# Row-maximum and coefficient transposes issued with 128 stationary columns

## The diff under test

`max_parts` is widened from 32 to 128 columns; the added 96 are set to zero once at the start. `mT` transposes all 128 columns into 128 partitions of the bank; the copy behind it still takes the first 32. `coefT` transposes two tiles of 64 columns at once, two transposes in place of four; the result holds experts of even tiles in partitions 0 to 63 and of odd tiles in 64 to 127, in 256 columns in place of 512. ScalarE copies 128 x 256 in place of 64 x 512. The store to DRAM is issued as two DMAs, one for each half of the partitions, with pieces of 128 tokens, and the waits on it count two DMAs. The layout in DRAM is as before.

```diff
--- before.py
+++ after.py
@@ -257,7 +257,7 @@
         v_sb = sb("v_sb", [P, 2, NT, VPAD])
         max_out = sb("max_out", [P, 2, S], BF16)
         row_max = sb("row_max", [P, 2, HG, NT])
-        max_parts = sb("max_parts", [P, MAX_PARTS, HG * NT], BF16)
+        max_parts = sb("max_parts", [P, P // (HG * NT), HG * NT], BF16)
         max_rows = sb("max_rows", [MAX_PARTS * HG * NT, P], BF16)
         probs = sb("probs", [P, HG, HEAD_COLS])
         ev = sb("ev", [P, S])
@@ -272,7 +272,7 @@
         x1 = sb("x1", [P, 2, NT, D])
 
         x1T = sb("x1T", [P, S])
-        coef_T = x1T[0:E, :]
+        coef_T = x1T[:, 0:S // 2]
         th = sb("th", [P, NT, E])
         sfc = sb("sfc", [P, NT * E])
         pair_hi = sb("pair_hi", [P, NT * NG * 4])
@@ -458,9 +458,12 @@
                             .then_inc(maxrows_in[i], 16)
                     if kind == "coefT":
                         after(sp, seg, ob_free, BANK_O, task)
-                        sp.dma_start(coef_dram[par], coef_T[:, :]).then_inc(coef_stored, 16)
+                        for t in range(2):
+                            sp.dma_start(coef_dram[par].rearrange("e (k t q) -> t e k q", t=2, q=P)[t],
+                                         coef_T[t * E:(t + 1) * E, :].rearrange("e (k q) -> e k q", q=P))\
+                                .then_inc(coef_stored, 16)
                     if kind == "c":
-                        after(sp, seg, coef_stored, ("coefT",), ("coefT", n, 0), 16)
+                        after(sp, seg, coef_stored, ("coefT",), ("coefT", n, 0), 16 * 2)
 
                         before = ("h", n, 2 * i - 2) if i >= 2 else ("h", n - 1, UNITS - 3 + 2 * i)
                         after(sp, seg, h_done, ("h",), before)
@@ -537,7 +540,7 @@
                         mm.then_inc(sm_full, 1)
                     if kind == "mT":
                         after(pe, seg, maxparts_done, ("mT",), task)
-                        pe.transpose(sm[0:MAX_PARTS * HG * NT, 0:P // 2].bitcast(BF16),
+                        pe.transpose(sm[:, 0:P // 2].bitcast(BF16),
                                      max_parts[:, :, :].rearrange("p a b -> p (a b)"), id_bf[:, :])\
                             .then_inc(sm_full, 1)
                     if kind == "st":
@@ -583,8 +586,9 @@
                         mm.then_inc(ob_full, 1)
                     if kind == "coefT":
                         after(pe, seg, coef_done, ("coefT",), task)
-                        for t in range(NT):
-                            mm = pe.transpose(ob[0:E, t * P:(t + 1) * P], chosen[:, t, :], id_sb[:, :])
+                        for tt in range(NT // 2):
+                            mm = pe.transpose(ob[:, tt * P:(tt + 1) * P],
+                                              chosen[:, 2 * tt:2 * tt + 2, :].rearrange("p t e -> p (t e)"), id_sb[:, :])
                         mm.then_inc(ob_full, 1)
                     if kind == "g":
                         bank_free(pe, seg, a_done, ("g",), task)
@@ -657,7 +661,7 @@
                     if kind == "x1T":
                         after(act, seg, ob_full, BANK_O, task)
 
-                        after(act, seg, coef_stored, ("coefT",), ("coefT", n - 1, 0), 16)
+                        after(act, seg, coef_stored, ("coefT",), ("coefT", n - 1, 0), 16 * 2)
                         act.activation(x1T[:, :], ob[:, :], ACT.Copy)
 
                         after(act, seg, u_full, ("u",), ("u", n - 2, UNITS - 1))
@@ -668,7 +672,7 @@
                                        scale=0.5).then_inc(ob_free, 1)
                     if kind == "coefT":
                         after(act, seg, ob_full, BANK_O, task)
-                        act.activation(coef_T[:, :], ob[0:E, :], ACT.Copy).then_inc(ob_free, 1)
+                        act.activation(coef_T[:, :], ob[:, 0:S // 2], ACT.Copy).then_inc(ob_free, 1)
                     if kind == "g":
                         after(act, seg, g_full, ("g",), task)
 
@@ -756,6 +760,7 @@
 
             dve.memset(filler[:, :], 1.0).then_inc(filler_done, 1)
             dve.memset(q_stack[64:STACK, :, :], 0.0).then_inc(const_done, 1)
+            dve.memset(max_parts[:, MAX_PARTS:, :], 0.0)
             dve.memset(half_power[:, :], -0.5).then_inc(const_done, 1)
             dve.memset(gs[:, :, NG:NG + TOPG], -BIG)
             dve.memset(g_keep[:, :, TOPG:8], -BIG)
```

## The program it belongs to

```python
q, k, v = split_heads(x @ Wq.T), split_heads(x @ Wk.T), split_heads(x @ Wv.T)
scores = where(causal, q @ k.T * head_size ** -0.5, -inf)
x = layernorm(x + (softmax(scores) @ v) @ Wo.T)
scores = sigmoid(x @ router_w.T)              # (T, 64)
sfc = scores + e_bias
# the best 4 of 8 groups by the sum of their two best, then the best 8 experts
w = scores[topk_idx] / (sum + 1e-20) * 2.5
coef = zeros((T, 64)).at[token, topk_idx].add(w)
h = silu(x @ Wg[e]) * (x @ Wu[e]) * coef[:, e]
x = layernorm(x + sum_e(h @ Wd[e]) + shared(x))
```

## Baseline

| what | value |
|---|---|
| median of three runs | 1000.0 us |
| profiled execution, span | 1000.2 us |
| PE busy | 951.2 us (95%) |
| DVE, POOL, ACT busy | 763.3, 621.4, 463.2 us |
| chain that ended last | PE 69%, DVE 19%, issue 4%, DMA 3%, ACT 3%, POOL 2% |
| transposes of maxima, L540 | 32, with 32 stationary columns, median 229 ns, weight loads 92 ns |
| transposes of coefficients, L587 | 32 (4 for each of 8 sequences), with 64 stationary columns, median 272 ns, weight loads 110 ns |
| PE waits before L540 for DVE | 5.3 us in 7 waits |
| POOL waits for the load of `coef_b` | 34.0 us in 7 waits |

### Its profile

One profiled execution on the slowest core, in us unless ns is written; L12 is line 12 of the kernel. 1 busy time (PEld: TensorE's weight loads), 2 busy tenths in 40 slices (PEclk: granted clock), 3 DMA queues, 4 the chain that ended last, 5 costly groups with the idle time before them and its releaser, 6 DMA issues.

```text
span 1000.2 us, 16087 instructions
## 1 busy us (share of the span) xinstructions
PE 951.2 (95%) x5014; PEld 579.0 (58%) x5014; DVE 763.3 (76%) x2374; ACT 463.2 (46%) x882; POOL 621.4 (62%) x666
## 2 busy tenths in 40 slices
PE   5799989999999999999999999999999999998996
PEld 2344556666566655665666655666566656655563
DVE  4666767789967997789967997789967986587555
ACT  2344445454454545455454544454454545433332
POOL 1532127766676657766676657775677667775784
PEclk8699999999999999999999999999999999999999
DMA  8441135322633344322623344322633332322331
GB/s 292 148 153 51 35 117 162 126 97 82 214 97 120 103 152 153 121 93 83 216 98 117 116 146 154 119 86 88 218 95 112 109 104 85 109 93 83 107 120 54
DMA packets 62532, 120.65 MB, mean 121 GB/s; under 512 B 6512, under 2 KB 34032, under 8 KB 62064
## 3 DMA queue, kind: packets, MB, share of 16 engines
q1 hardware_dynamic: 62448, 119.62, 37.0%
HBM read 97.32 MB, written 22.02 MB: 119 GB/s over the span
## 4 chain that ended last, share of the span: by engine, by line
PE 69%; DVE 19%; issue 4%; DMA 3%; ACT 3%; POOL 2%; SPq 0%; POOLq 0%; DVEq 0%
PE acc L617 9%; PE st L552 6%; PE ob L564 6%; PE sm L534 6%; PE pu L493 5%; PE pg L493 5%; PE pg L494 5%; PE pg L495 5%; PE pu L494 5%; PE pu L495 5%; DVE max_out L919 4%; DVE hid L987 3%; PE acc L489 3%; PE acc L607 3%; DVE hid L978 3%
## 5 line engine op out<-in xcount | busy, mean ns | idle before, releaser
L731 POOL TENSOR_TENSOR hid<-hid,coef_b 128x512 f32<-128x512 f32 x255 | 328.6, 1289 | 161.3 <-DVE hid L987 126.4
L680 ACT ACTIVATE hid<-pg 128x512 f32<-128x512 f32 x264 | 157.8, 598 | 341.9 <-PE pg L495 341.3
L919 DVE CUSTOM_DVE_ANT_0 max_out<-sm,causal_sb 128x128 bf16<-128x128 f32 (+3 forms) x512 | 236.9, 484 | 102.5 <-PE sm L534 101.3
L978 DVE SCALAR_TENSOR_TENSOR hid<-hid,pg 128x512 f32<-128x512 f32 x264 | 180.3, 683 | 96.1 <-ACT hid L680 96.1
L735 POOL TENSOR_TENSOR hid_lo<-hid,hid_hi 128x512 fp32r<-128x512 f32 x127 | 163.2, 1285 | 80.5 <-ACT hid_hi L687 79.3
L652 ACT ACTIVATE probs<-st 128x512 f32<-128x512 f32 (+1 forms) x384 | 187.5, 525 | 31.8 <-PE st L552 30.0
L987 DVE TENSOR_TENSOR hid<-hid,pu 128x512 f32<-128x512 f32 x256 | 174.4, 681 | 9.4 <-PE pu L495 5.2
L534 PE MATMUL sm<-k_stack,q_stack 72*128 72x128 bf16 (+3 forms) x512 | 138.0, 310 | 14.2 <-DMA k_stack<-k_rows_dram 10.9
L717 POOL TENSOR_SCALAR_AFFINE_SELECT probs<-probs 128x256 f32<-128x256 f32 x256 | 102.6, 426 | 75.5 <-ACT probs L652 75.5
L493 PE MATMUL pg<-x_hi,wg_hi 128*128 128x512 f32 x256 | 143.2, 559 | 1.5 <-DVE hid L978 1.3
L493 PE MATMUL pu<-x_hi,wu_hi 128*128 128x512 f32 x256 | 124.6, 487 | 6.9 <-DVE hid L987 6.7
(11 more groups left out here) (133 smaller groups left out, 1251.8 us busy)
## 6 DMA issues: line engine op xcount, KB each, us to landing
coef_b<-coef_dram SPq DMA_DIRECT2D x128, 512.0 KB, 3.9
q_rows_dram<-qk_parts SPq DMA_DIRECT2D x24, 384.0 KB, 3.3
k_rows_dram<-qk_parts SPq DMA_DIRECT2D x24, 384.0 KB, 3.7
q_stack<-q_rows_dram SPq DMA_DIRECT2D x64, 144.0 KB
k_stack<-k_rows_dram SPq DMA_DIRECT2D x64, 144.0 KB
xT_sb<-in_xT SPq DMA_DIRECT2D x8, 256.0 KB, 4.1
y<-in_x SPq DMA_DIRECT2D x8, 256.0 KB, 4.3
out<-out_sb SPq DMA_DIRECT2D x8, 256.0 KB, 2.7
```

Of the source, the lines that this page charges most:

```text
L731: pool.tensor_tensor(hid[:, i % 3, :], hid[:, i % 3, :], coef_b[:, half % 2, j, :], ALU.mult)\
L919: last = dve.tensor_tensor_reduce(out=max_out[:, seg.nth(BANK_SM, task) % 2, col:col + wide], in0=sm_of(seg, task)[:, col:col + wide], in1 ...
L978: dve.scalar_tensor_tensor(hid[:, i % 3, :], hid[:, i % 3, :], 1.0, pg[:, :], ALU.add, ALU.mult).then_inc(a_done, 1)
```

## A guess before measuring

TensorE was taken to set the pace. Maxima (3.8 us) and coefficients (1.3 us) take 5.1 us off it; some 75% reaches the end, less 0.3 for the store: 3.5 us, so 996.5 us, range 991.5 to 1001.5.

## On the chip

Run time stayed within half a per cent, down by 0.33%.

Over 20 runs each, the changed kernel took 997.57 us (median; 995.25 to 1000.38) and the kernel before 1000.89 us (998.73 to 1005.0). The ratio is 0.9967, with a 95% interval from 0.9958 to 0.9975: the kernel is 3.3 us faster. The profiled execution of after has a span of 998.3 us, against 1000.2 us before.

A forecast was written before the change was run, and what follows sets the result against it.

The forecast's parts named there:

- the maxima: At the 32 transposes of maxima: 128 columns instead of 32 save 0.15 us at 25 of them, 3.8 us.
- the coefficients' part: At the coefficients: fewer transposes save 1.3 us of TensorE over eight sequences; the two-DMA store loses about 0.3 us once.
- TensorE sets the pace: Where the change acts: TensorE is busy 95% of the span, so some 75% of its savings reach the end.
- What the price is: At the transpose of maxima: the narrow 32-column load isn't hidden under the matmul before; hiding it saves 0.1 to 0.19 us.
- The transposes of coefficients: At each sequence's coefficients: two transposes take half of four's 0.33 us, saving 0.16 us times 8, 1.3 us.
- The store: At the coefficients' store: second DMA issued 0.5 us later; only the last of seven GpSimd waits reaches TensorE, 0.3 us lost.
- the way that the forecast named to the other side: Maxima give nothing, narrow load being free; second store delays all eight sequences 0.5 us, 4 against 1.3 saved: 1002.7 us.

## Afterwards

### Why the prediction held in sum, and which step failed

The forecast was 996.5 us against 1000.0, 3.5 us less. Measured were 997.57 us against 1000.89, 3.3 us less (ratio 0.9967, interval 0.9958 to 0.9975). The sum held although one of its terms was far off. By the middle values the maxima gave 3.5 us where the forecast had 2.8 (75% of 3.8), and the coefficients' part lost 0.7 us where it had a gain of 0.7; that the errors nearly cancel is luck.

**TensorE sets the pace: right.** It is busy for 95% of the span before and after. The forecast let 75% of what TensorE saves arrive at the end; of the 3.4 us saved at the maxima that is 2.6 us. The maxima alone measured 3.5 us by their ratio, with an interval from 2.1 to 4.9, so nearly all of it arrived by the middle, but 75% isn't excluded.

**The wider transposes of maxima are the main cause of the gain.** The forecast was that the transpose with 32 columns pays for being narrow, and that a wider one saves 0.15 us at 25 of 32. With only the maxima widened the kernel took 997.03 us against 1001.03 us (ratio 0.9965, interval 0.9951 to 0.9979), within the intervals as much as the whole change brings. The traces show 0.18 us saved (0.483 to 0.303 us from the gate product before the transpose to the matmul behind it) at 19 transposes, 3.4 us. The other 13 save little or nothing, since waits decide their times: seven stand in the first part, where fill products surround them, and six start 1.01 us after the product before in both kernels. So the count was too high and the size too low, and these nearly cancel (3.8 us forecast off TensorE, 3.4 measured); the share that arrives was by the middle too low.

**What the price is was named wrongly.** The forecast said that a narrow weight load isn't hidden. It isn't: it starts 0.32 us behind the start of the product before. But the load takes 92 ns with 32 columns and 95 ns with 128, the 128-column load isn't hidden either (it starts 0.23 us behind that product's start), and the price stands on both sides of the transpose: 0.32 us instead of 0.24 ahead of it and 0.16 instead of 0.07 behind it. With 64 columns the time around it was 0.50 us and the kernel took 1000.98 us against 1000.94; with 96 columns it was 0.29 us and the kernel took 995.77 us against 1001.03. So it depends on whether the transpose has more than 64 columns, as the products around it have. The Trainium skill, page TensorEngine Tiling (Array Packing), section Tiling Modes, offers divisions of the array by 32, 64 or 128 columns and says that changing the mode drains TensorE. If the number of stationary columns picks the division, 32 and 64 columns pay on the way in and out, and 96 and 128 do not. The four bf16 widths here agree; the fp32 transposes of coefficients with 64 columns paid no such price, so the change of the division as the cause is argued and not shown.

**The transposes of coefficients: about the right size.** Forecast were 0.16 us at eight sequences. The traces show 0.22 us at seven: four transposes in 0.44 us up to the start of the next matmul became two in 0.22 us. In the first sequence a wait behind them hides it.

**The store: this step failed.** The forecast was that of GpSimd's seven waits for coefficients only the last reaches TensorE, so that the second store costs 0.3 us once. With nothing changed but the store split in two the kernel took 1004.67 us against 1001.03 (ratio 1.0044, interval 1.0028 to 1.0059). With one unsplit store that is only issued behind another small one it took 1005.28 us against 1000.94 (ratio 1.0041, interval 1.0029 to 1.0054). So neither the split nor the small pieces are needed for the cost. What the two kernels share is a second DMA and coefficients that arrive later: counted from the first transpose of coefficients, GpSimd's multiplication starts 0.71 us later with the split and 0.64 us later with the small store (means of its seven waits, one trace each), and this costs some 4 us over the kernel. Of the 0.64 us, 0.28 are the later issue and 0.36 are a load that takes longer to land, and why it does stays open, as no run delays the store without a second DMA. In the trace with the small store each of the six stretches from one sequence's transposes of coefficients to the next one's is longer than before, by 0.43 to 1.11 us, 4.2 us in sum. Behind the last transposes, the only place where the forecast saw a loss, TensorE's wait for VectorE's `hid` grows by 0.36 us (1.98 against 1.62), its next wait, for GpSimd's `hid_lo`, shrinks from 0.78 to 0.11 us, and the time to the end isn't longer (94.55 us against 94.69). The traces show two ways from GpSimd's late multiplication to TensorE, beside the one of the forecast:

- VectorE's subtraction on the next sequence's projections is held until GpSimd has finished. With the small store it lasts 1.79 us instead of 0.98 at the second sequence, and some 7 us later TensorE waits 0.47 us for VectorE's `row_max`, where it waited for nothing before, and 0.57 us instead of 0.38 for its `hid`. Such waits are where TensorE loses the time in the first five of the six stretches.
- The mask of the probabilities stands behind the multiplication on GpSimd, and TensorE's products of probabilities wait for it. At the seventh sequence they waited 1.95 us with the split store and 1.38 us with the small one, against 0.27 us before. Part of that is scatter: with the maxima at 64 and 96 columns and the store as before they waited 1.22 and 1.38 us.
- At the last sequence nothing fills in. This was the only way that the forecast saw. In the changed kernel the multiplication there comes 0.25 us later, about the 0.3 us of the forecast.

TensorE has only one wait for GpSimd's product in the table of waits, and the forecast took the other six sequences to have slack. They had little: the waits stand under other names, for VectorE's `hid` and `row_max`, and as "issue" ahead of the products of probabilities.

**How the coefficients' part nets out.** The coefficients' part alone measured ratio 1.0007 (0.9994 to 1.0019), so about 0, where the forecast had roughly 0.7 us of gain (75% of 1.3 less 0.3). The 1.5 us saved on TensorE (7 x 0.22) and a copy shorter by 0.21 us (0.38 us instead of 0.59) pay for the later coefficients, no more. In that kernel GpSimd's multiplication is 0.32 us later (mean of the seven waits, one trace). An estimate: if each of the seven passes its lateness on in full, 2.2 us are lost and 1.5 saved, a loss of 0.7 us, as the ratio's middle says. Of the way that the forecast named to the other side, its second half, the delay in all sequences, was real, though less than the 0.5 us it took; its first half, that the narrow transpose is free, was not.

### What to carry to other kernels

If a small matmul or transpose stands among full-width ones, look at the spacing of starts on both sides of it, not at its own duration. Padding it with zero columns past 64 can free time on both sides: here it freed 0.18 us at each of 19 bf16 transposes and cost one clearing at the start. A step through DRAM that another engine waits for must not be made longer by even one issue without asking what stands behind the waiting instruction in its queue, and what it holds up on another engine: a wait table lists only the last releaser, so an engine with "no waits" for the late one isn't proof of slack.

### What the runs showed of the hardware

- **The price of few stationary columns.** A bf16 transpose with 32 or 64 columns between full-width products costs 0.18 to 0.21 us more of TensorE than one with 96 or 128 (0.483 and 0.501 us around it against 0.288 and 0.303). That this is the price of changing the division is argued from the widths. The fp32 transposes of coefficients with 64 columns showed no such price: they and their 128-column form both start 0.17 us behind the product before, and, worked out from the starts (0.438 us for four, 0.222 us for two), each takes 0.108 us and the next matmul follows the last after another 0.006 us in both. Why fp32 differs here wasn't tried. Ahead of products that have 32 stationary columns themselves, at six transposes, the narrow form is no worse: the next matmul comes 0.125 us (median) behind the start of a transpose with 32 columns, and 0.146 us behind one with 64 or 128.
- **VectorE held by GpSimd.** The subtraction of 128x512 elements, with both inputs in SBUF and 0.68 us long by itself, ended 0.55 us after the multiplication behind which it was held in every trace, whatever its start. A shorter one is held too: the operation on `max_parts` that stands ahead of the transposes, with both inputs in SBUF and 0.17 us long by itself, took 1.20 us at six places and ended 0.03 us after GpSimd's operation. `var_eps`, with 4 elements per partition and 0.17 us long by itself, took 1.05 us and ended 0.03 us after GpSimd. The Trainium skill, page SBUF — State Buffer, section Who interferes with whom, says that a VectorE instruction with two SBUF inputs contends with a GpSimd instruction that reads SBUF, and that the port pair they share is an exclusive lock; the durations here agree: each held instruction ends about its own length after GpSimd, less some 0.13 us.
- **The clock behind a wait.** Behind the last sequence's wait the granted clock falls for a while, and in the trace of after for longer (us; busy time of each engine; then PEclk, DMA share, GB/s), before:

```profile
912.00:920.00 8.00, 5.60 (x16) 3.52 (x15) 7.33 (x17) 1.37 (x3) 5.96 (x5) 0.81 0.28 100
920.00:930.00 10.00, 9.94 (x37) 6.41 (x36) 5.70 (x9) 3.72 (x7) 7.26 (x7) 0.98 0.36 116
```

and after:

```profile
909.00:917.00 8.00, 5.53 (x15) 3.53 (x14) 7.33 (x17) 1.23 (x3) 5.88 (x5) 0.74 0.27 101
917.00:927.00 10.00, 9.95 (x32) 5.96 (x31) 5.42 (x9) 3.43 (x6) 6.29 (x6) 0.87 0.36 116
```

Between 914 and 917 us of after the granted clock is 0.50, the lower level of 1.2 GHz, and products of 512 columns follow each other at 0.43 us instead of 0.23. In this pair of traces the kernel after was 3.2 us ahead when the last sequence began and 1.9 us at the end. The trace with the maxima alone lost 1.2 us in the same place, and the one with 96 columns had no fall of the clock there. So this is likely a part of the scatter between single executions, and the profiled pair shows less of the gain than the medians do.
